# A graph layer on one core: edges first, norm and key projection tile by tile, y kept in place, attention dealt out

## The chip, the cores and the metric

The kernel runs on one core of a Trainium2 chip. It is one program of five instruction streams: TensorE (PE), VectorE (DVE), ScalarE (ACT), GpSimd (POOL) and SyncE (SP), which only starts transfers. The metric is the device time of one execution in microseconds (us); lower is better.

## The reference

1250 nodes with 1024 features, 40000 weighted edges. Everything is float32.

```
xn = layernorm(x)
x  = x + gnn(xn, edges, W, b) + linear_attention(xn, W_qkv, b_qkv)     # 16 heads of 64
x  = x + mixture_of_experts(layernorm(x))                              # 8 experts, top 2

gnn:  c   = w * rsqrt(w_out[src] * w_in[dst])                # sums of the weights by node
      agg = segment_sum(xn[src] * rsqrt(deg_out[src]) * c, dst) * rsqrt(deg_in)
      relu(agg @ W + b)
attention:  pq, pk = elu(q) + 1, elu(k) + 1
            kv = pk^T v (per head);  z = 1 / (pq . sum(pk) + 1e-6);  attn = (pq kv) * z
```

The kernel computes the graph part as A (xn W): y = xn W by tiles, and a dense adjacency A of 1250 x 1250, summed up from the edges.

## The kernel before, in words

The nodes are ten tiles of 125. A float32 product is done as three products of rounded parts: each operand is split into a high part and the low rest (`_hi`, `_lo`), and `three` (line 1250) issues hi x hi, hi x lo, lo x hi; all big matmuls of the trace stand under its lines 1252 to 1254. A weight block is 512 columns wide and comes in eight slices of 128 rows; ScalarE makes the high part (`split_hi`), VectorE the low part (`split_lo`).

The stages are: an opening (norm of the ten tiles, transposes to `xt_hi` and `xt_lo`, and the first edge work); two attention groups `cg`, each with ten key tiles, ten value tiles, and twelve query units `q` (four pairs of heads `j`, three cuts of the 1250 rows); the y product in two halves of the columns, tiles n = 0 to 19; the aggregation A y, the second norm and the router; and the experts. Order is written by hand, engine by engine, with semaphores between.

Three side jobs run through these stages.

- Edge records. VectorE finds for each block of 10 edge columns the place of every record (`places`, line 792), with a count by TensorE (`prefix`, line 1272). GpSimd scatters the records to memory, one transfer per column, 320 in all (line 696), and then loads them sorted (`rl_b`, line 702). The first four blocks are placed in the opening, the others one per two units.
- Adjacency. The sorted records are worked off in 104 groups of four chunks (`chunk_group`, line 1382). For a group VectorE makes two one-hots (line 981, `ohd` and `ohs`) and adds the result to `adj` (line 1000); ScalarE and GpSimd scale one-hots by the weights (`mvt`, lines 539 and 705); TensorE multiplies (lines 1396 and 1404); ScalarE clears the PSUM (line 545). `groups_at` (line 389) says after which slice s of which y tile n a group stands: from tile 2 on, 104 groups over 144 slices.
- Attention. `attend` (line 1321) multiplies the ten tiles of a finished pair with `kvblk`, two tiles at a time; VectorE divides (`attention`, line 890).

All of y goes to memory (`y_d`) and comes back as whole rows after the adjacency is done; it is scaled by the degree and split, and only then can the aggregation start.

Of the kernel before, what the change touches and what calls it, by code (L numbers as in the profile page):

```python
# [5 lines left out]
F32 = mybir.dt.float32  # L6
# [19 lines left out]
QCUT = [0, 418, 834, 1250]  # L26
UNITS = 2 * NT + 3 * PAIRS

# [4 lines left out]
HEADB = 4  # L33
# [6 lines left out]
GT0 = 2  # L40
BW = 132
RB = 4
MAGIC = 1.5 * 2.0**23

CONST = 10
# [45 lines left out]
def build(nc, x, edges_c, w_c, wmain, bqkv, bg, wr_t, wpre, wgate, wpost, out, debug=None):  # L91
    with ExitStack() as ctx:
# [24 lines left out]
        xt_hi = at(A, [128, HC, T], FR, "xt_hi")  # L117
        xt_lo = at(A + 40000, [128, HC, T], FR, "xt_lo")
# [5 lines left out]
        xin = at(WR, [TT, 2, D], F32, "xin")  # L124
        ec = at(WR + 8192, [TT, 2, EC], I32, "ec")
        wc = at(WR + 10752, [TT, EC], F32, "wc")
        tc = at(WR + 12032, [TT, 2, EC], F32, "tc")
        oh_d = at(WR + 14592, [TT, EC, NT], BF16, "oh_d")
        oh_s = at(WR + 20992, [TT, EC, NT], BF16, "oh_s")
        hq = at(WR + 27392, [80, 8, NT], F32, "hq")  # L130
        mask80 = at(WR + 27712, [80, 8, NT], F32, "mask80")
        hs = at(WR + 28032, [80, NT], F32, "hs")
        sel80 = at(WR + 28096, [80, NT], F32, "sel80")
        hsel = at(WR + 28160, [80, NT, NT], F32, "hsel")
        nch = at(WR + 28576, [TT, NB], F32, "nch")
        incl = at(WR + 29088, [TT, NB], F32, "incl")
        base = at(WR + 29600, [TT, NB], F32, "base")
        iotak = at(WR + 30112, [KP, 4], F32, "iotak")
        ge = at(WR + 30144, [KP, 4, NB], F32, "ge")
        offk = at(WR + 31744, [KP, 4], I32, "offk")  # L140
        low_b = at(WR + 32704, [KP, 1], F32, "low_b")
        slot = at(WR + 32736, [KP, 2, 4], F32, "slot")
        woffk = at(WR + 32768, [KP, 1], I32, "woffk")
        trif = at(WR + 31776, [TT, TT], F32, "trif")
        laterf = at(WR + 32288, [TT, BC, BC], F32, "laterf")

        phik = at(WR, [TT, NT, SC], F32, "phik")
# [5 lines left out]
        bq = at(WR + 51072, [128, PAIRS], F32, "bq")  # L153
# [51 lines left out]
        poff = at(A + 80000, [1, NCH], I32, "poff")  # L205
# [4 lines left out]
        yraw = at(RAW, [TT, 4, D], F32, "yraw")  # L210
# [37 lines left out]
        wrt = at(o, [128, HC, NX], F32, "wrt")  # L248
# [22 lines left out]
        x_in = [sem(f"x_in{i}") for i in range(2)]  # L271
# [26 lines left out]
        bias_free = sem("bias_free")  # L298
# [21 lines left out]
        adj_sum = sem("adj_sum")  # L320
        ch_mm = sem("ch_mm")
# [3 lines left out]
        y_in = [sem(f"y_in{i}") for i in range(4)]  # L325
# [72 lines left out]
        def _(sp):  # L398
            def load_group(g, first=False):
                for p in range(4):  # L400
                    if not first:
                        sp.wait_ge(lo_ok, g * 8 + 2 * p - 6)
                    sp.dma_start(raw[:, 2 * p:2 * p + 2, :], wm_v[:, g, 2 * p:2 * p + 2, :]).then_inc(raw_in[p], 16)

            for c in range(2):
                in_two(sp, xin[:, c, :], x_v[:, c, :], x_in[c])
            load_group(0, first=True)
            for i in range(2, NT):
                sp.wait_ge(tr_done, i - 1)
                in_two(sp, xin[:, i % 2, :], x_v[:, i, :], x_in[i % 2])  # L410
# [4 lines left out]
            sp.dma_start(poff[:, :], offs_d.rearrange("(o k) -> o k", o=1)).then_inc(offs_in, 16)  # L415
# [7 lines left out]
            load_group(7)  # L423
            for g in range(2):
                with sp.Fori(0, NT // 2) as it:
                    for c in range(2):
                        sp.wait_ge(g_evac, it * 2 + (g * NT + c + 1))
                        in_two(sp, y_v[:, it * 2 + c, g, :], ty[:, :], y_st[c])

            sp.wait_ge(g_evac, 2 * NT)  # L430
            sp.dma_start(bgb[:, :], bg.partition_broadcast(TT)).then_inc(bg_in, 16)
            for c in range(2):
                sp.wait_ge(y_st[c], 32 * NT)
                sp.wait_ge(sa_st[c], 64)
            for j in range(NT):
                if j >= 4:
                    sp.wait_ge(yl_ok, j - 3)
                in_two(sp, yraw[:, j % 4, :], yt_v[:, j, :], y_in[j % 4])
# [39 lines left out]
        def _(act):  # L478
# [10 lines left out]
            split_hi(0, s0_hi, first=True)  # L489

            def norm_root(i):
                act.wait_ge(var_ok, i + 1)
                act.activation(rstd[:, 0:1], rstd[:, 1:2], ACT.Sqrt).then_inc(std_ok, 1)

            def norm_hi(c, i):
                act.wait_ge(tr_done, i + 1)
                act.copy(xt_hi[:, :, bass.ds(i * TT, TT)].rearrange("p (b h) t -> p b h t", b=2),
                         P[:, 2 * c:2 * c + 2, 0:500].rearrange("p b (h t) -> p b h t", h=4)).then_inc(hi_x, 1)

            norm_root(0)  # L500
            for i in range(1, NT):
                norm_root(i)
                norm_hi((i - 1) % 2, i - 1)
            norm_hi(1, NT - 1)

            for cg in range(HG):
                act.wait_ge(bias_free, cg + 1)
                for k in range(2):
                    act.dma_start(bkv[:, k, :], bqkv[cg * SC + (k + 1) * D:cg * SC + (k + 1) * D + SC].partition_broadcast(TT)).then_inc(bias_in, 16)
                act.dma_start(bq[:, :], bqkv[cg * SC:(cg + 1) * SC].rearrange("(j p) -> p j", p=128),  # L510
                              allow_slow_non_contiguous=True).then_inc(bias_in, 16)
# [12 lines left out]
                act.wait_ge(bias_in, cg * 48 + 48)  # L524
                for q in range(3 * PAIRS):
                    j, n = q // 3, QCUT[q % 3 + 1] - QCUT[q % 3]
# [5 lines left out]
                    act.activation(e_b[:, q % 2, 0:n], P[:, q % 4, 0:n], ACT.Exp, bias=bq[:, j:j + 1]).then_inc(act_step, 1)  # L532
                    act.activation(t_b[:, q % 2, 0:n], P[:, q % 4, 0:n], ACT.Relu, bias=bq[:, j:j + 1]).then_inc(q_evac, 1)
# [13 lines left out]

            act.wait_ge(phiq_ok, 24)
            for n in range(2 * NT):
# [11 lines left out]
                if n >= 1:  # L561
                    act.wait_ge(y_st[(n - 1) % 2], 32 * ((n + 1) // 2))
                act.copy(ty[:, :], P[0:TT, n % 4, :]).then_inc(g_evac, 1)
            act.activation(rstd[:, 0:1], ones[0:TT, 0:1], ACT.Sqrt).then_inc(act_step, 1)

            act.wait_ge(adj_sum, NGR + 2)

            def adj_hi(i, h):
                act.copy(w_hi[:, 5 * h:5 * h + 5, :],
# [1025 lines left out]
```

## Time and profile before

| | us |
|---|---|
| runs, median (lowest to highest) | 1611.13 (1610.2 to 1614.26) |
| profiled execution, own time | 1608.28 |
| its span, first to last instruction | 1606.6 |
| busy PE, DVE, ACT, POOL | 1390.0, 950.3, 437.1, 620.7 |
| mean granted clock of TensorE | 0.919 |

The page gives busy times and shares over the whole span, the chain of work that ended last, and the groups of instructions with the idle time before them. The windows give the same by stage, with the granted clock (1.00 is the full level, 0.50 the low one). In a timeline each row is a start, a length, an engine, a line and an operation; the bracket behind it is the idle time before it and who ended it. Recorded lengths overlap a little; the distance from start to start is the time that an instruction takes in a row of its kind.

### The profile page before, as it was taken

The numbers are of one execution on the slowest core, as the hardware profiler recorded it, in microseconds if no ns is written. First come the engines' busy times: TensorE is split into PE (matmuls) and PEld (weight loads), VectorE is DVE, ScalarE is ACT, GpSimd is POOL, SyncE is SP. The second block draws the span as 40 slices with busy tenths as digits, with TensorE's granted clock in tenths as the row PEclk, the third lists the DMA queues.
The fourth block names the chain that finished last, engine by engine and source line by source line (L and its number), as shares of the span: only waits on it lengthen the run. The fifth ranks groups of instructions, "written<-read, shape, count | busy, mean of one in ns | idle before, by whom it ended". The sixth has DMA issues, their size and how long they took to land.

```text
span 1606.6 us, 22632 instructions
## 1 busy us (share of the span) xinstructions
PE 1390.0 (87%) x7624; PEld 1170.1 (73%) x7624; DVE 950.3 (59%) x1881; ACT 437.1 (27%) x871; POOL 620.7 (39%) x560
## 2 busy tenths in 40 slices
PE   1469989859998869999969999666999999999996
PEld 1358778848778857777757777535897897897894
DVE  7966555645645368898866555595426436436431
ACT  2112011211111215565542000302324324324220
POOL 3588888888888702222211111003022122122210
PEclk9579999979999979999989999656999999999998
DMA  4320221230212230000036334407366566566531
GB/s 136 79 68 4 54 55 19 35 84 3 55 31 41 36 103 21 20 21 21 21 89 179 124 102 136 146 2 216 107 180 199 144 185 200 143 194 195 146 103 34
DMA packets 70381, 149.79 MB, mean 93 GB/s; under 512 B 19734, under 2 KB 30142, under 8 KB 70305
## 3 DMA queue, kind: packets, MB, share of 16 engines
q1 hardware_dynamic: 45400, 108.64, 21.9%
q0 software_dynamic: 22896, 38.65, 11.2%
q10 hardware_dynamic: 2009, 1.51, 0.3%
q8 instruction: 45, 0.74, 0.2%
q14 instruction: 31, 0.25, 0.1%
HBM read 116.19 MB, written 34.82 MB: 94 GB/s over the span
## 4 chain that ended last, share of the span: by engine, by line
PE 74%; DVE 15%; DMA 4%; issue 4%; ACT 1%; ACTq 0%; SPq 0%; POOL 0%; DVEq 0%; POOLq 0%; PEldq 0%
PE P L1252 20%; PE P L1253 20%; PE P L1254 20%; PE P L1404 6%; PE P L1511 2%; DVE s_lo L817 1%; PE P L1457 1%; DMA bq<-bqkv 1%; PE P L1317 1%; DVE hits L1154 1%; DMA yraw<-y_d 1%; DMA attn_d<-sa 1%; PE P L1277 1%; PE P L1396 1%; PE P L1331 1%
## 5 line engine op out<-in xcount | busy, mean ns | idle before, releaser
L696 POOL DMA_INDIRECT rec_d<-rec_b,place_e x320 | 405.8, 1268 | 133.3 <-issue 133.3
L1252 PE MATMUL P<-s_hi,xt_hi 128*125 128x512 f32 x480 | 205.1, 427 | 3.9 <-DVE s_lo L817 3.9
L1253 PE MATMUL P<-s_lo,xt_hi 128*125 128x512 f32 x480 | 192.6, 401 | 0.0
L1254 PE MATMUL P<-s_hi,xt_lo 128*125 128x512 f32 x480 | 192.2, 401 | 0.0
L1252 PE MATMUL P<-ex_hi,s_hi 128*128 128x392 f32 x512 | 176.5, 345 | 5.2 <-PE P L1254 5.2
L1253 PE MATMUL P<-ex_lo,s_hi 128*128 128x392 f32 x512 | 175.0, 342 | 0.0
L1254 PE MATMUL P<-ex_hi,s_lo 128*128 128x392 f32 x512 | 174.4, 341 | 0.0
L753 POOL DMA_INDIRECT out<-arow,places_tok x32 | 41.4, 1293 | 332.4 <-DVE arow L1226 323.5
L705 POOL TENSOR_TENSOR mvt<-ohd,rl_b 128x252 f32<-128x252 bf16 x104 | 64.1, 616 | 198.2 <-DVE ohd L981 198.2
L1215 DVE TENSOR_TENSOR gf<-sg,P 128x392 f32<-128x392 f32 x32 | 18.0, 563 | 200.6 <-ACT sg L631 200.6
L1076 DVE TENSOR_TENSOR s_lo<-raw,s_hi 128x512 fp32r<-128x512 f32 x192 | 121.4, 687 | 0.0
L1404 PE MATMUL P<-mvt,ohs 128*125 128x128 f32 x832 | 117.9, 285 | 2.4 <-ACT mvt L539 0.2
L609 ACT CAST s_hi<-raw 128x512 fp32r<-128x512 f32 x192 | 107.0, 621 | 31.0 <-PEq L1548 28.9
L1254 PEld LDWEIGHTS P<-s_hi,xt_lo 128*125 128x125 f32 x480 | 91.3, 190 | 23.5
L1252 PEld LDWEIGHTS P<-s_hi,xt_hi 128*125 128x125 f32 x480 | 92.0, 192 | 21.0 <-DVE xt_lo L839 4.2
L1253 PEld LDWEIGHTS P<-s_lo,xt_hi 128*125 128x125 f32 x480 | 92.0, 192 | 16.9
L1252 PE MATMUL P<-s_hi,g_hi 128*98 128x512 f32 x256 | 103.6, 405 | 0.3 <-PE P L1254 0.3
L1404 PEld LDWEIGHTS P<-mvt,ohs 128*125 128x125 f32 x832 | 99.5, 189 | 5.6 <-issue 1.0
L1252 PEld LDWEIGHTS P<-ex_hi,s_hi 128*128 128x128 f32 x512 | 96.6, 189 | 8.3 <-issue 8.3
L1253 PE MATMUL P<-s_lo,g_hi 128*98 128x512 f32 x256 | 100.6, 393 | 0.0
L1254 PE MATMUL P<-s_hi,g_lo 128*98 128x512 f32 x256 | 100.4, 392 | 0.0
L539 ACT ACTIVATE mvt<-ohd,rl_b 128x126 f32<-128x126 bf16 x208 | 71.9, 394 | 98.0 <-DVE ohd L981 97.7
(258 smaller groups left out, 2733.2 us busy)
## 6 DMA issues: line engine op xcount, KB each, us to landing
raw<-wmain SPq DMA_DIRECT2D x32, 512.0 KB, 5.4
raw<-wpre SPq DMA_DIRECT2D x32, 512.0 KB, 5.5
raw<-wgate SPq DMA_DIRECT2D x32, 512.0 KB, 4.4
raw<-wpost SPq DMA_DIRECT2D x32, 512.0 KB, 4.8
rec_d<-rec_b,place_e POOLq DMA_INDIRECT x320, 2.6
attn_d<-sa SPq DMA_DIRECT2D x8, 625.0 KB
xin<-x SPq DMA_DIRECT2D x10, 448.0 KB
y_d<-ty SPq DMA_DIRECT2D x20, 224.0 KB
```

What stands on the lines that cost most here:

```text
L539: act.activation(mvt[:, k % 2, c, 0:TT + 1], ohd[:, k % 2, c, 0:TT + 1], ACT.Copy, scale=rl_b[:, k * CG + c, 0:2].bitcast(F32)).then_inc(m ...
L609: act.copy(dst[:, s, :], raw[:, s, :]).then_inc(hi_ok, 1)
L696: pool.indirect_dma_start(out=rec_d, out_offset=bass.IndirectOffsetOnAxis(ap=place_e[:, k:k + 1], axis=0), in_=rec_b[:, k, :].bitcast(F32) ...
L705: nc.gpsimd.tensor_tensor(mvt[:, k % 2, 2:CG, 0:TT + 1], ohd[:, k % 2, 2:CG, 0:TT + 1], rl_b[:, k * CG + 2:(k + 1) * CG, 0:2].bitcast(F32) ...
L753: pool.indirect_dma_start(out=out, out_offset=place(e, a, 1), in_=arow[a][:, :], in_offset=None, bounds_check=T - 1, oob_is_err=False).the ...
L1076: v.tensor_tensor(lo[:, q, :], raw[:, q, :], hi[:, q, :].bitcast(F32), ALU.subtract).then_inc(lo_ok, 1)
L1215: v.tensor_tensor(gf[:, m % 2, :], sg[:, m % 2, :], P[:, 2 + m % 2, 0:CAPR], ALU.mult).then_inc(gf_ok, 1)
L1252: mm(out, lh, rh, start=first, stop=False)
L1253: mm(out, lh, rl_, start=False, stop=False)
L1254: return mm(out, ll, rh, start=False, stop=last)
L1404: ins = mm(flat[0:TT, low:][:, bass.ds(spot[c], 128)], ohs[:, p, c, :], mvt[:, p, c, :], start=False, stop=True, skip_group_check=True)
L1511: ins = nc.tensor.transpose(P[:, h % 2, a * CA:(a + 1) * CA], rows[:, a, h * 128:(h + 1) * 128], ident[0:CA, 0:CA])
```

## The change

It has six parts.

1. Opening. All ten x tiles have a place of their own (where `xt_lo` will be written, tile by tile). VectorE does the statistics of tiles 0 and 1, then all edge work that GpSimd did in part before, and the places of block 0. The norm itself moves to ScalarE (`norm_rows`). Norm, transposes and split of tile i + 1 are issued inside key tile i of the first group. The places of blocks 1 to 31 are spread, one per two units, over both groups.
2. Layout. `xt_hi` and `xt_lo` are stored tile by tile, 128 columns apart, with a zero column behind the 125. The query cuts are 4, 4 and 2 tiles (504, 504, 252 columns).
3. Dealt-out attention. The five parts of a pair are issued between slices of the next pair's query units (`DEALT`); those of the last pair between slices of the next stage (`TAIL`).
4. Biases. Both groups' query biases are loaded once, and the second group's other biases as soon as the first's have been used.
5. y in place. The second half of the columns is split from PSUM straight into `y_hi` and `y_lo`, which take the places of the finished `xt` tiles; the first half still goes to memory and back, in two loads. The degree is applied to the adjacency rows (`adj_hi`, `adj_lo`, one block of 125 columns at a time), not to y.
6. Adjacency. Half of its clearing is done by VectorE in the second group, half by GpSimd after the scatter. Its groups start at tile 12: 104 groups over 56 slices.

```diff
-HEADB = 4
+STATS = [(0, 2), (2, 3), (3, 5), (5, 7), (7, 9), (9, 10)]
-GT0 = 2
+START = 96
+DEALT = [(1, 0), (1, 2), (1, 4), (1, 6), (2, 0)]
+TAIL = [(0, 4), (0, 6), (1, 0), (1, 2), (1, 4)]
...
-        SPOTS = 8 * (2 * NT - GT0)
+        SPOTS = 8 * (2 * NT - 1) - START
         def groups_at(n, s):
-            at_ = 8 * (n - GT0) + s
-            return [k for k in range(NGR) if n >= GT0 and k * SPOTS // NGR == at_]
+            at_ = 8 * n + s - START
+            return [k for k in range(NGR) if k * SPOTS // NGR == at_]
...
+            sp.wait_ge(lo_ok, 8 * NG)
+            for c in range(2):
+                sp.wait_ge(y_st[c], 32 * (NT // 2))
+            in_two(sp, yraw[:, :, :], y_v[:, 0:YB, 0, :], y_in[0])
...
             for cg in range(HG):
                 for i in range(NT):
+                    if cg == 0 and i + 1 < NT:
+                        norm_hi(i + 1)
+                        b = i // 2 + 2
+                        if b < len(STATS):
+                            if i % 2 == 0:
+                                norm_root(b)
+                            else:
+                                norm_rows(b)
                     act.wait_ge(kv_evac, cg * 20 + (i + 1))
...
+                else:
+                    act.copy(y_hi[:, n - NT, SC:], P[0:TT, n % 4, :]).then_inc(yh_ok, 1)
+                    y_high(n - NT)
...
+            for a, b, c in ((ZEROS, 75 * BW, 0), (86 * BW, NB * BW, 0), (75 * BW, 86 * BW, 1)):
+                pool.wait_ge(sa_st[c], 64)
+                nc.gpsimd.memset(adj[:, a:b], 0.0).then_inc(adj_zero, 1)
...
             def places_at(u):
-                if u % 2 == 0 and HEADB + u // 2 < NBLK:
-                    places(HEADB + u // 2)
+                if u % 2 and (u + 1) // 2 < NBLK:
+                    places((u + 1) // 2)
...
+                    if cg == 0 and i + 1 < NT:
+                        b = i // 2 + 2
+                        if i % 2 and b < len(STATS):
+                            row_scales(b)
+                        norm_lo(i + 1)
+                        if i % 2 == 0 and b < len(STATS):
+                            row_stats(b)
+                    places_at(cg * UNITS + i)
...
             dve.wait_ge(adj_sum, 2)
+            dve.wait_ge(adj_zero, 3)
             dve.wait_ge(rl_in, 16)
...
+                    if n > NT and j in (2, 5):
+                        y_low(n - 1 - NT, 1 if j == 2 else 0)
...
+                        if q >= 4 and (q % 3, s) in DEALT:
+                            attend(cg, q // 3 - 1, (DEALT.index((q % 3, s)),))
```

Three places show how instructions stand now. The first is ScalarE in the key tiles of the first group. Before, each tile had one Exp (into `e_b`) and one Relu (into `t_b`):

```order
L518 ACTIVATE e_b<-t_b 125x512 [waits phik_ok,kv_evac]
L519 ACTIVATE t_b<-t_b 125x512
L518 ACTIVATE e_b<-t_b 125x512 [waits phik_ok,kv_evac]
L519 ACTIVATE t_b<-t_b 125x512
L518 ACTIVATE e_b<-t_b 125x512 [waits phik_ok,kv_evac]
```

Now, over two tiles (`xt_hi` is the high part of a transposed tile, `rsx` the roots, `xin` the rows being normalised):

```order
L521 CAST xt_hi<-P 128x8x125 [waits tr_done]
L510 ACT_TABLE_LOAD
L510 ACTIVATE rsx<-mvx 125x2 [waits var_ok]
L553 ACT_TABLE_LOAD [waits phik_ok]
L553 ACTIVATE e_b<-t_b 125x512 [waits kv_evac]
L554 ACTIVATE t_b<-t_b 125x512
L521 CAST xt_hi<-P 128x8x125 [waits tr_done]
L516 ACTIVATE xin<-xin,nbx,rsx 125x1024 [waits nb_ok]
L516 ACTIVATE xin<-xin,nbx,rsx 125x1024
L553 ACTIVATE e_b<-t_b 125x512 [waits phik_ok,kv_evac]
```

The high part of the next tile stands behind the Exp and Relu of this one, which wait for VectorE's evacuation (`kv_evac`).

The second is VectorE at the start of the adjacency build. Before (`rl_in` is the landing of the sorted records, `ch_mm` a group's matmuls):

```order
L975 MEMSET mvt 128x8
L981 TENSOR_TENSOR ohd<-iota,rl_b 128x4x125 [waits rl_in,adj_sum]
L981 TENSOR_TENSOR ohs<-iota,rl_b 128x500
L981 TENSOR_TENSOR ohd<-iota,rl_b 128x4x125
L981 TENSOR_TENSOR ohs<-iota,rl_b 128x500
L993 TENSOR_LOAD woff
L994 ISA
L981 TENSOR_TENSOR ohd<-iota,rl_b 128x4x125 [waits ch_mm]
```

Now:

```order
L1055 MEMSET mvt 128x8
L1062 TENSOR_TENSOR ohd<-iota,rl_b 128x4x125 [waits rl_in,adj_zero,adj_sum]
L1062 TENSOR_TENSOR ohs<-iota,rl_b 128x500
L1062 TENSOR_TENSOR ohd<-iota,rl_b 128x4x125
L1062 TENSOR_TENSOR ohs<-iota,rl_b 128x500
L913 TENSOR_TENSOR s_lo<-raw,s_hi 128x512 [waits hi_ok] x8
L1071 TENSOR_TENSOR y_lo<-P,y_hi 125x512 [waits yh_ok]
L1073 TENSOR_TENSOR y_lo<-yraw,y_hi 125x512 [waits yh_ok]
L1083 TENSOR_LOAD woff
L1084 ISA
L1062 TENSOR_TENSOR ohd<-iota,rl_b 128x4x125 [waits ch_mm]
```

The low part of the last weight block (`s_lo`, needed by tile 10 of y) now stands between the wait for the records and the first group.

The third is TensorE inside the build. Before, behind the last products of a group (`mvt`, `ohs`) one or two slices of y follow:

```order
L1404 ISA [waits mvp_ok]
L1404 MATMUL P<-mvt,ohs 125x128
L1252 MATMUL P<-s_hi,xt_hi 125x512
L1253 MATMUL P<-s_lo,xt_hi 125x512
L1254 MATMUL P<-s_hi,xt_lo 125x512
L1252 MATMUL P<-s_hi,xt_hi 125x512
L1253 MATMUL P<-s_lo,xt_hi 125x512
L1254 MATMUL P<-s_hi,xt_lo 125x512
L1396 ISA [waits ohd_ok,zero_ok]
L1396 MATMUL P<-rl_b,ohd 128x4
```

Now, in most slots, a second group follows the first at once:

```order
L1497 ISA [waits mvp_ok]
L1497 MATMUL P<-mvt,ohs 125x128
L1489 ISA [waits ohd_ok,zero_ok]
L1489 MATMUL P<-rl_b,ohd 128x4
L1489 ISA
```

The slices of y that stood between two groups stand ahead of the first of them.

## Rows read from the trace of the kernel before

**Rows 1.** Windows: stretch; its length; busy us by engine; granted clock; DMA share; GB/s.
```profile
0.00:98.00 98.00, 33.15 (x189) 28.07 (x190) 82.75 (x166) 18.13 (x30) 49.26 (x52) 0.67 0.34 91
593.00:821.00 228.00, 222.02 (x1626) 176.58 (x1626) 193.64 (x310) 134.98 (x328) 62.25 (x102) 0.99 0.07 21
1043.00:1062.00 19.00, 13.92 (x34) 8.11 (x33) 18.60 (x57) 3.01 (x6) 0.00 (x0) 0.52 0.06 23
```

**Rows 2.** Waits of TensorE: us in total, times, longest.
```profile
PE P L1277 <- DVE bkt_oh L789: 28.6, 10, 11.6
...
PE P L1252 <- DVE y_lo L1034: 15.9, 3, 13.7
...
PE P L1389 <- DVE mvt L975: 10.8, 1, 10.8
```

**Rows 3.** Timeline of GpSimd: start, us, engine, line, operation, idle before.
```profile
54.48 1.30 POOL L696 DMA_INDIRECT rec_d<-rec_b,place_e  x1 [36.03 <-issue]
...
556.34 1.21 POOL L696 DMA_INDIRECT rec_d<-rec_b,place_e  x1 [0.30 <-issue]
561.50 0.61 POOL L702 DMA_DIRECT2D rl_b<-rec_d  x1 [3.96 <-DMA rec_d<-rec_b,place_e]
```

**Rows 4.** Timeline of ScalarE, first weights.
```profile
10.83 1.14 ACT L487 CAST s_hi<-raw 128x512 fp32r<-128x512 f32 x2 [6.74 <-DMA raw<-wmain]
```

**Rows 5.** Timeline of VectorE in the opening.
```profile
10.24 2.18 DVE L768 TENSOR_SCALAR tc<-tc 125x320 f32<-125x320 f32 x1
...
19.00 0.69 DVE L776 SCALAR_TENSOR_TENSOR bkt<-tc 125x320 bf16<-125x320 f32 x1
...
23.01 3.48 DVE L779 TENSOR_TENSOR oh_d<-iota,tc 125x3200 bf16<-125x3200 f32 x1
...
48.07 0.25 DVE L796 COPY upto<-P 125x100 f32<-125x100 f32 x1
...
53.20 0.17 DVE L811 SCALAR_TENSOR_TENSOR place_e<-pk 125x10 int32<-125x10 f32 x1
```

**Rows 6.** Groups by line: count | busy us, mean ns of one | idle before.
```profile
L823 DVE BATCH_NORM_STATS2 stats<-xin 125x6 f32<-125x512 f32 x20 | 12.7, 678 | 0.0
...
L518 ACT ACTIVATE e_b<-t_b 125x512 f32<-125x512 f32 x20 | 12.6, 632 | 118.2 <-DVE t_b L918 118.1
...
L839 DVE TENSOR_TENSOR xt_lo<-P,xt_hi 128x1000 fp32r<-128x1000 f32 x10 | 11.9, 1192 | 0.0
...
L497 ACT CAST xt_hi<-P 128x1000 fp32r<-128x1000 f32 x10 | 9.8, 982 | 2.2 <-PE P L1261 2.2
...
L518 ACT ACT_TABLE_LOAD x1 | 1.3, 1283 | 20.2 <-DVE t_b L918 20.2
...
L715 POOL MEMSET vo<- 125x1200 f32 x1 | 1.1, 1098 | 7.5 <-DVE xt L1049 7.5
```

**Rows 7.** Timeline of TensorE, one slice and one group; transposes after two aggregations.
```profile
600.29 0.40 PE L1252 MATMUL P<-s_hi,xt_hi 128*125 128x512 f32 x1
...
601.00 0.26 PE L1396 MATMUL P<-rl_b,ohd 128*128 128x4 bf16 x4
...
601.99 0.47 PE L1252 MATMUL P<-s_hi,xt_hi 128*125 128x512 f32 x1
...
876.83 1.04 PE L1450 MATMUL P<-ident,at 125*128 125x125 f32 x8
```

**Rows 8.** Timeline of TensorE, first value tile and first y tile.
```profile
165.70 0.77 PE L1252 MATMUL P<-s_hi,xt_hi 128*125 128x512 f32 x1
...
568.32 0.78 PE L1252 MATMUL P<-s_hi,xt_hi 128*125 128x512 f32 x1
```

**Rows 9.** Timeline of VectorE in the adjacency build.
```profile
610.18 0.69 DVE L981 TENSOR_TENSOR ohs<-iota,rl_b 128x500 f32<-128x500 f32 x1
...
611.38 0.69 DVE L1000 TENSOR_TENSOR adj<-adj,P 125x528 f32 x1
612.00 0.69 DVE L981 TENSOR_TENSOR ohs<-iota,rl_b 128x500 f32<-128x500 f32 x1
```

More of the change, by code:

```diff
@@ L39 @@
 KP = NCH // 4
-GT0 = 2
+START = 96
 BW = 132
 RB = 4
+ZEROS = 46 * BW
+YB = 8
 MAGIC = 1.5 * 2.0**23
-CONST = 10
+CONST = 11
 NX = 8
@@ L133, in build @@
[L133 to L142, printed above, removed]
@@ new lines, in build @@
+        low_b = at(WR + 29952, [KP, 1], F32, "low_b")
+        slot = at(WR + 29984, [KP, 2, 4], F32, "slot")
+        woffk = at(WR + 30016, [KP, 1], I32, "woffk")
+        trif = at(WR + 29024, [TT, TT], F32, "trif")
+        laterf = at(WR + 29536, [TT, BC, BC], F32, "laterf")
+        statx = at(WR + 30048, [TT, NT, 2, 6], F32, "statx")
+        mvx = at(WR + 30528, [TT, NT, 2], F32, "mvx")
+        rsx = at(WR + 30624, [TT, NT], F32, "rsx")
+        nbx = at(WR + 30688, [TT, NT], F32, "nbx")
@@ L268, in build @@
         h2_d = dram("h2_d", [T, D])
-        x_in = [sem(f"x_in{i}") for i in range(2)]
+        x_in = [sem(f"x_in{i}") for i in range(NT)]
         edges_in = sem("edges_in")
@@ L324, in build @@
         nsc_ok = sem("nsc_ok")
-        y_in = [sem(f"y_in{i}") for i in range(4)]
+        y_in = [sem(f"y_in{i}") for i in range(2)]
         yh_ok = sem("yh_ok")
@@ L398, in _, with load_part @@
         def _(sp):
+            def load_part(g, p, first=False):
+                if not first:
+                    sp.wait_ge(lo_ok, g * 8 + 2 * p - 6)
+                sp.dma_start(raw[:, 2 * p:2 * p + 2, :], wm_v[:, g, 2 * p:2 * p + 2, :]).then_inc(raw_in[p], 16)
             def load_group(g, first=False):
                 for p in range(4):
[L401 to L406, printed above, removed]
+                    load_part(g, p, first)
+            for i in range(3):
+                in_two(sp, xin[:, i, :], x_v[:, i, :], x_in[i])
             load_group(0, first=True)
-            for i in range(2, NT):
-                sp.wait_ge(tr_done, i - 1)
-                in_two(sp, xin[:, i % 2, :], x_v[:, i, :], x_in[i % 2])
+            for i in range(3, NT):
+                in_two(sp, xin[:, i, :], x_v[:, i, :], x_in[i])
             sp.wait_ge(gstep, 2)
@@ L592, in _ @@
             root(0)
-            with act.Fori(0, NT - 1) as i:
+            with act.Fori(0, NT - 2) as i:
+                for h in range(2):
+                    adj_hi_half(i + 2, h, i * 2 + (h + 3))
                 h2_out(i)
                 root(i + 1)
+            h2_out(NT - 2)
+            root(NT - 1)
             h2_out(NT - 1)
@@ new lines, in _ @@
+            steps.then(v.tensor_reduce(iotak[:, :], ge[:, :, :], X, ALU.add))
+            places(0)
+            steps.then(v.tensor_scalar(low_b[:, :], iotak[:, 0:1], float(NB - CG), None, ALU.min))
+            steps.then(v.tensor_scalar(slot[:, 0, :], iotak[:, :], float(NB - 1), low_b[:, 0:1], ALU.min, ALU.subtract))
+            steps.then(v.tensor_scalar(slot[:, 1, :], slot[:, 0, :], 2.0, float(512 - 2 * BW), ALU.is_ge, ALU.mult))
+            v.scalar_tensor_tensor(out=offk[:, :], in0=slot[:, 0, :], scalar=float(BW), in1=slot[:, 1, :], op0=ALU.mult, op1=ALU.add)
@@ L1284, in _, with prefix_at @@
                start=True, stop=True).then_inc(graph_mm, 1)
-            for i in range(1, NT):
-                if i >= 2:
-                    pe.wait_ge(lo_x, i - 1)
-                norm_transposes(i % 2, i)
-                if i == 2 or (i >= 3 and i % 2):
-                    prefix((i - 1) // 2)
-            pe.wait_ge(lo_x, NT)
-            def prefix_at(u):
-                if u % 2 and HEADB + (u + 1) // 2 < NBLK:
-                    prefix(HEADB + (u + 1) // 2)
+            prefix(0)
+            def prefix_at(u, s):
+                if u % 2 == 0 and s == 4 and u // 2 + 1 < NBLK:
+                    prefix(u // 2 + 1)
             def row_tile(out, i, g, first, last, between=None):
@@ L1324, in attend @@
                     pe.wait_ge(kvblk_ok, cg * 8 + 8)
-                for gg in range(5):
+                for gg in units:
                     u = 5 * j + gg
@@ L1356, in _ @@
                 for q in range(3 * PAIRS):
-                    j, a = q // 3, QCUT[q % 3]
-                    n = QCUT[q % 3 + 1] - a
+                    j, cut = q // 3, slice(QCUT[q % 3], QCUT[q % 3 + 1])
+                    m = cut.stop - cut.start
                     if q < 4:
```

388 lines of the change are left out of this document (212 added, 176 removed).

## The prediction

> **What bounds the kernel now.** I read the windows by stage first, then the waits of TensorE, then the timelines around the places where it stands still. The reader should see three kinds of stretch. In the opening, until 98 us, TensorE is busy for 33 of 98 us and VectorE for 83 [rows 1]: VectorE normalises tile after tile, and the first projection starts behind it. In the two attention stages TensorE is nearly full, with holes at the hand-overs; the longest, 11.6 us [rows 2], is the wait for the second group's bias rows. From 593 to 821 us, where the y product and the adjacency build are interleaved, TensorE is busy for 222 of 228 us at a granted clock of 0.99 [rows 1]. Ahead of that stretch it waits 10.8 us for the clearing of the adjacency, behind it 15.9 us for y to come back [rows 2]. The scatter of edge records on GpSimd is a second line: 320 records from 54.5 to 557 us, back to back, 1.57 us apart [rows 3]. It is hidden before, because the first reader, the adjacency build, starts only at 591 us.
>
> My sum is a chain of four dates: the first record, the records ready, the adjacency build, the first aggregation.
>
> **1. Opening.** The row statistics of two tiles now come ahead of the edge work, so VectorE starts it when two x tiles are in. The trace does not show their landing; the weights queued behind them land at 10.8 [rows 4]; I take 8.5, plus 2.9 us for statistics and scales: 11.4 instead of 9.9. The edge arithmetic (six passes over 320 columns) took until 19, since most ran beside GpSimd's own passes over the same records: 2.18 us for one that is no wider than the 0.69 us one after them [rows 5]. Those GpSimd passes move to VectorE. I take about 0.45 us for each: 3 us less the 9 of before, then two one-hots of 3.4, six record passes of 0.4, and as before the counts, the bucket bases and `places` (5.3 us, from 48.07 to 53.37 [rows 5]). The first place is ready at 37 instead of 53.3. Bounds: 35, and 46 if the passes stay as slow as beside GpSimd.
>
> TensorE's first key projection then starts at 40 instead of 98. But its ten tiles no longer find ready operands. Each pair goes round a ring between ScalarE and VectorE, in program order on both: table switch and root 1.5, Exp and Relu 1.3, high part 1.0, low part 1.2, `places` 5.3, evacuation 0.7, Exp and Relu 1.3, high part 1.0, low part 1.2, statistics of two tiles 3.1 [rows 5, 6]; in all 17.5 us. TensorE itself needs 15 for two tiles (2 x 8 x 0.71, two sets of transposes at 1.04 [rows 7], and a prefix that I put at 1.5). So the ring sets the pace, 8.7 us a tile, and the values stage starts at about 120 instead of 165.7 [rows 8]: 45 us earlier, not 58.
>
> **2. Records.** With the pace of the ring, `places` comes every 17.5 us, but GpSimd empties a block in 15.7. It starts early, starves through the first five blocks, and meets block 6 at about 143. From there it is bound by itself: 26 x 15.7 gives 552. The load of the records goes out 4 us after that [rows 3], and beside it GpSimd now clears 7,128 columns of the adjacency: at the 1.1 us that 1,200 columns take [rows 6], 6.5 us. VectorE can go on at 563 (bounds 554, if no block starves, and 571). That is 4 us ahead of the same point before.
>
> **3. TensorE's way to tile 10.** VectorE's wait for the records stands ahead of its low-part split of the last weight group. So tile 10 of the y product cannot start before them, although the adjacency build starts only at tile 12. On its own line TensorE is there at 120 plus the 402.6 us between the two starts [rows 8], less 11.6 for the bias wait, less about 5 for attention that is dealt between projections (it waits for less, but three times per group `places` stands ahead of the evacuation that it needs, 4.5 us each), plus ten tiles of 5.7 and the rest of attention 2: 565. The cut of the queries in 504, 504 and 252 columns adds 40 columns to 5,000, under 1 us per group if cost goes by columns; I take 0, at most 5. The two lines meet: tile 10 starts at 566. Tiles 10 and 11 take 11.4 and some 1.5 us of low clock after the wait: 579. On ScalarE, y's other half comes back only after that split (571) and a 2 MB load (I take 9.5, bounds 6 and 15), and ScalarE's copies stand ahead of its first two scaled one-hots. I take 583 for the first group.
>
> **4. Adjacency build.** 104 groups in 56 slots instead of 144. Before, TensorE was the bound. Now it needs 56 x 0.71 + 104 x 0.99 = 143 us [rows 7], but VectorE three passes per group, 1.82 us from one to the next where nothing holds it [rows 9]: 189. Fourteen y low parts at 0.65 and register loads every fourth group (I take 4) make 202. ScalarE has two scaled one-hots and a clearing, 1.3 us a group, and two y copies per tile; the hand-over from sum to clearing to next group leaves about 0.4 us free by my count, so VectorE is the bound. The stage ends at 785 instead of 827. What is late next: sums of the degrees, two roots, and the first scaled rows, about 5.5 us, as long as tile 19 on TensorE beside it. The first aggregation starts at 791.
>
> **5. Behind it.** Scaling by the degree moves from y to the adjacency rows: ten passes of 125 columns on ScalarE and VectorE each per tile, about 3 us, beside 14 us of TensorE. I cost it at nothing; if uncovered it would be 3 us for each of ten tiles. From there I leave the trace as it is. Before, the transposes after two aggregations start at 876.8 [rows 7]; two aggregations are 120 matmuls of 0.237, so an unhindered start would have been 848.4. Gain: 848.4 - 791 = 57 us. The profiled execution's span of 1606.6 (own time 1608.3) becomes 1549.6 (1551.3); against the median, 1611.1 - 57 = 1554. I write 1553.
>
> **Rivals.**
> A. Clock, in part: the build leaves TensorE busy 143 of 202 us, 70%. From 1043 to 1062, where it also waits for VectorE between short groups, it is busy 73% at a granted clock of 0.52; at 97% it has 0.99 [rows 1]. Against it: that stretch began at the low level, this one begins after two dense tiles, and at the low level TensorE would be full and rise again. Half of the stage low: at the low level a slot of two groups takes at most 2 x (0.71 + 1.98) = 5.4, 2.75 us a group, so 2.28 on average instead of 1.94: +35, 1588. The Trainium skill, "TensorE: Matmul & The Clock Gate", section "A second HAM failure mode: psum-queue depth-cycling", says that short idle moments between groups of matmuls can be frequent enough for the clock to swing between its two levels, and throughput then falls though the bursts run at the high one; by it this case would be the rule here, and rows 1 show it for one stretch and not for the other.
> B. The slower end: the whole build at the low level, 48 slots of 5.4 and 8 of 3.4, 286 us: +84, 1637. It decides from 2.5 us a group (57/104 = 0.55 above 1.94). For it, the same row; against it, that a full TensorE got the high level back each time.
> C. Late front: the ring takes over 20 us per pair, or the dealt attention waits as long as before: tile 10 at 590, time 1578. For it: VectorE has about 13.6 of 17.5 us of work in the ring and waits in order.
> D. Early front: GpSimd does not starve, records at 554, TensorE there as early: 1543.
> That y in place doesn't do what it says (ScalarE waits for the half that still travels, as TensorE did for 13.7 us [rows 2]) would cost about 10 us once and lies in the forecast's own range.
>
> **How the numbers follow.** Forecast 0.60, its own range 1538 to 1570; A 0.15, B 0.05, C 0.12, D 0.08. The range for 8 in 10 goes from D's lower side to A: 1536 to 1592. A measurement of this kernel tells 0.3%, about 5 us, from no change. All cases but B are faster, so faster 0.94; of B's 0.05 most is slower: slower 0.04, same 0.02.
>
> **What would show it.** First record near 38 us, first projection near 40, key tiles 8 to 9 us apart; scatter ending near 552 and TensorE idle or just arriving at tile 10 when it does; the build from about 583 to 785 with VectorE over 95% busy, TensorE near 70%, clock near 1.0; no wait of TensorE for y above 2 us; about 758 us from the first aggregation to the end, as before. I am wrong if TensorE, and not GpSimd or VectorE, sets the date of tile 10 by more than 10 us, if a group in the build takes over 2.1 us, or if the clock there is below 0.9.

## The result and the profile after

The changed kernel takes 1586.97 us (median; 1582.94 to 1587.2) against 1612.26 us: a ratio of 0.984, 95% interval 0.982 to 0.986. It is faster, as forecast, but by 25 us (1.6%) and not by 57. The profiled execution of it lasts 1586.87 us, its span 1585.2 against 1606.6.

The windows by stage, as in [rows 1]: stretch, its length, busy time of TensorE, its weight loads, VectorE, ScalarE and GpSimd, granted clock, DMA share, GB/s.

```profile
0.00:98.00 98.00, 57.28 (x325) 46.69 (x325) 76.08 (x162) 35.90 (x45) 42.66 (x50) 1.00 0.46 116
588.00:817.00 229.00, 199.29 (x1413) 156.64 (x1414) 199.33 (x322) 131.95 (x324) 62.07 (x102) 0.97 0.01 4
```

The opening is denser: TensorE is busy for 57 of the first 98 us, where it was 33. But the adjacency build, with 56 slices beside it where there were 139, still takes 229 us, and now neither TensorE nor VectorE fills it.

The timeline of GpSimd, as in [rows 3]: the first record, the last, the load of the records and the clearing beside it.

```profile
42.81 1.28 POOL L749 DMA_INDIRECT rec_d<-rec_b,place_e  x1 [36.03 <-issue]
...
556.55 1.21 POOL L749 DMA_INDIRECT rec_d<-rec_b,place_e  x1 [0.30 <-issue]
559.76 0.61 POOL L755 DMA_DIRECT2D rl_b<-rec_d  x1 [2.00 <-DMA rec_d<-rec_b,place_e]
560.36 6.13 POOL L760 MEMSET adj<- 125x3828 f32 x3
```

The timeline of TensorE at the dates that the prediction gives, as in [rows 8]: first key projection, first value tile, last matmul of y's tile 9, tile 10, first group of the build, its long matmuls, the first aggregation.

```profile
44.63 0.76 PE L1334 MATMUL P<-s_hi,xt_hi 128*125 128x512 f32 x1 [8.35 <-DVE s_lo L913]
...
123.77 0.47 PE L1334 MATMUL P<-s_hi,xt_hi 128*125 128x512 f32 x1 [0.30 <-DVE s_lo L913]
...
557.27 0.40 PE L1336 MATMUL P<-s_hi,xt_lo 128*125 128x512 f32 x1
570.60 0.76 PE L1334 MATMUL P<-s_hi,xt_hi 128*125 128x512 f32 x1 [12.93 <-DVE s_lo L913]
...
585.49 0.25 PE L1489 MATMUL P<-rl_b,ohd 128*128 128x4 bf16 x4
588.21 1.13 PE L1497 MATMUL P<-mvt,ohs 128*125 128x128 f32 x8 [2.47 <-ACT mvt L581]
...
822.87 0.47 PE L1334 MATMUL P<-y_hi,w_hi 125*125 125x512 f32 x1 [0.41 <-DVE w_lo L1120]
```

The waits of TensorE and of VectorE (us in total, times, longest), to set beside [rows 2]. The 13.7 us for y to come back are gone; what is new stands in the build.

```profile
PE P L1334 <- DVE s_lo L913: 28.4, 5, 12.9
PE P L1489 <- DVE ohd L1062: 14.8, 20, 1.1
...
PE P L1413 <- DVE sa L975: 12.4, 4, 3.2
...
PE P L1489 <- ACT P L587: 6.8, 17, 1.1
DVE ohd L1062 <- PE P L1497: 26.7, 38, 2.0
```

**Where the build loses its time.** VectorE is busy for 199 us, as the sum had it (202). It also waits 27 us for groups to end on TensorE, and TensorE waits in turn. The reason stands in neither list of waits. It is in the answers for the line in which TensorE loads the 16 spot registers of four groups (line 1410 before, line 1505 after; duration least/median/most in ns, first and last start), and for the two lines of the matmuls whose place a register gives:

```profile
L1410 PEldq TENSOR_LOAD <-poff x26: 1101/1106/1687, 576.5 to 817.1; - x26
L1505 PEldq TENSOR_LOAD <-poff x26: 1101/1105/1291, 580.9 to 807.0; - x26
L1489 PEldq FUSED_REGOPS  x416: 46/46/46, 582.7 to 815.4; - x139
L1497 PEldq FUSED_REGOPS  x416: 46/46/46, 588.1 to 816.0; - x139
```

26 loads of 1.1 us are 28.7 us of TensorE's own sequence, and 832 small register operations another 38 us; two more operations behind each load (line 1506) add 0.3 us each time. None of it counts as busy. The timeline of TensorE around one load, with VectorE's one-hot for that group (736.84) and the next but one (741.69):

```profile
736.84 0.67 DVE L1062 TENSOR_TENSOR ohd<-iota,rl_b 128x500 bf16<-128x500 f32 x1
737.08 0.55 PE L1489 MATMUL P<-rl_b,ohd 128*128 128x4 bf16 x4
737.68 1.13 PE L1497 MATMUL P<-mvt,ohs 128*125 128x128 f32 x8
739.91 0.55 PE L1489 MATMUL P<-rl_b,ohd 128*128 128x4 bf16 x4 [1.10 <-DVE ohd L1062]
740.51 1.13 PE L1497 MATMUL P<-mvt,ohs 128*125 128x128 f32 x8
741.69 0.68 DVE L1062 TENSOR_TENSOR ohd<-iota,rl_b 128x500 bf16<-128x500 f32 x1 [0.93 <-PE P L1497]
```

Ahead of 739.91 TensorE stands for 1.10 us. The one-hot that the row names as releaser was ready at 737.51, over 2 us earlier. In the trace the load itself lasts from 738.12 to 739.22; it starts beside the last long matmuls, which end at 738.81. Behind it come the two operations of line 1506, until 739.65, and at 739.81 the first operation of the group itself. So 0.4 us of the stall are the load and 0.7 us what follows it; that the two add up to a load's length is chance. The group then ends late, and VectorE, which may write a one-hot only when the group two before it has ended, stands for 0.93 us.

### The profile page after: what moved, and what is told of

Read it like the earlier page. It is cut to its first block, busy times and chain, and to the rows that moved or that the text cites. A ratio compares the mean times of both kernels' runs of the same rounds, so it can differ in the third digit from the quotient of the medians.

```text
span 1585.2 us, 23040 instructions
## 1 busy us (share of the span) xinstructions
PE 1399.3 (88%) x7624; PEld 1162.8 (73%) x7624; DVE 936.0 (59%) x1945; ACT 478.4 (30%) x980; POOL 620.3 (39%) x558
## 4 chain that ended last, share of the span: by engine, by line
PE 51%; POOL 21%; issue 13%; DVE 11%; ACT 3%; DMA 2%; POOLq 0%; DVEq 0%; SPq 0%
POOL rec_d L749 20%; PE P L1334 13%; PE P L1335 13%; PE P L1336 13%; PE P L1497 5%; DVE ohd L1062 2%; PE P L1489 2%; PE P L1606 2%; PE P L1552 1%; DVE hits L1236 1%; ACT mvt L581 1%; DVE adj L1090 1%; DMA yraw<-y_d 1%; PE P L1545 1%; DVE ohs L1062 1%
## 5 line engine op out<-in xcount | busy, mean ns | idle before, releaser
L1497 PE MATMUL P<-mvt,ohs 128*125 128x128 f32 x832 | 121.4, 291 | 7.2 <-ACT mvt L581 2.5
L1062 DVE TENSOR_TENSOR ohd<-iota,rl_b 128x500 bf16<-128x500 f32 x104 | 70.8, 681 | 83.4 <-POOL adj L760 54.5
```

What stands on the lines that cost most here:

```text
L1062: v.tensor_tensor(oh[:, k % 2, :, 0:TT], iota[:, None, :].broadcast_to([128, CG, TT]), rl_b[:, k * CG:(k + 1) * CG, a:a + 1].broadcast_to( ...
L1497: ins = mm(flat[0:TT, low:][:, bass.ds(spot[c], 128)], ohs[:, p, c, :], mvt[:, p, c, :], start=False, stop=True, skip_group_check=True)
```

## Experiments

Ratios are medians against the kernel before on the same chip. The changed kernel has 1587.0. The kernel before has 1609 to 1613 from one chip to another, so a difference between two experiments can be off by some 3 us. The length of a build is taken from its first long matmul to the last sum on VectorE: 229.5 us in the changed kernel.

**1. The load elsewhere.** The load goes behind the fourth group; only the first one stays where it was.

```diff
-    if k % RB == 0:
-        spot[:] = spots_of(k)
     chunk_group(k, ...)
+    if k % RB == RB - 1 and k + 1 < NGR:
+        spot[:] = spots_of(k + 1)
```

> One edit to the changed kernel: TensorE loads the 16 spot registers of the next four groups right behind the fourth group's last matmul, and no longer right ahead of the first group's first. The trace of the changed kernel shows 26 such loads of 1.10 us, and in the build stage TensorE stands for about 1.1 us ahead of every fourth group. Theory 1 (the register load is what lengthens the loop): it then runs beside the last group's matmuls, VectorE's waits for group ends in the build fall from 28.8 us to under 12, and the time falls by 15 to 25 us, to about 1567. Theory 2 (two one-hot buffers make a loop without slack, and the load is only one of its disturbances): a fall of 3 to 12 us, to about 1579. Theory 3 (TensorE's clock, 0.87 to 0.97 in parts of the stage): no change, 1587.

Measured: 1589.1 us, ratio 0.985 (0.981 to 0.990): no change. TensorE now stands ahead of the slice instead (11.4 us in 13 waits), and VectorE's waits grew to 37 us. The profiled execution took 1594.2 us at a granted clock of 0.92 in the build, where the changed kernel has 0.97, so part of that growth may be the clock's. So this run doesn't hide the loads, and does not say what they cost.

**2. A third one-hot buffer.** Both one-hots come ahead of the sum and wait for one group earlier. ScalarE and GpSimd, whose `mvt` keeps two buffers, get a wait for the group two before.

```diff
-    dve.wait_ge(ch_mm, k + 1)
-    one_hot(k + 2, 5, ohd, ohd_ok)
+    dve.wait_ge(ch_mm, k)
+    one_hot(k + 2, 5, ohd_of, ohd_ok)   # buffer k % 3
+    one_hot(k + 2, 6, ohs_of, ohs_ok)
+    dve.wait_ge(ch_mm, k + 1)
     ...                                  # the sum
-    one_hot(k + 2, 6, ohs, ohs_ok)
```

> The changed kernel with a third buffer for the two one-hots of a group, and both one-hots of group k+2 ahead of the sum of group k on VectorE, so that a one-hot waits for group k-1 and not for group k. Everything else stands. Theory 1 (register load) and theory 2 (loop without slack) both say that VectorE no longer waits for group ends: build from 231 us to about 205, time down by 22 to 28, to about 1562. Told apart from theory 1 by the loads, which still take 1.1 us each here: if only a shorter load could help, the gain stays under 8 us. Theory 3 (clock): no change or some us slower, 1585 to 1592.

Measured: 1573.5 us, 0.977 (0.973 to 0.981): half of what was expected. Window of the build, and what TensorE waits for in it:

```profile
587.30:803.30 216.00, 192.00 (x1416) 154.62 (x1417) 195.12 (x323) 139.85 (x325) 76.61 (x102) 0.97 0.01 4
PE P L1502 <- issue: 14.0, 21, 1.2
```

The build is 13.5 us shorter and TensorE has become its bound: 192 us busy, 14 us "issue", which in these rows are the loads with the operations behind them, and some 10 us of other waits. VectorE still waits 20 us for groups to end, now ahead of the sum. Buffers decouple the two engines; they don't take TensorE's own work away.

**3. The split ahead of the wait.**

```diff
+    split_lo(7, s0_hi, s0_lo)
     dve.wait_ge(adj_zero, 3)
     dve.wait_ge(rl_in, 16)
     ...
-        if n == NT - 1:
-            split_lo(7, s0_hi, s0_lo, (j,))
```

> The changed kernel with one move: VectorE's low-part split of the last weight group goes ahead of its wait for the records and the clearing. Step 3 of the prediction says that tile 10 of the y product stands only for that order. Then tile 10 starts at about 558 us instead of 570.6, the first group's long matmuls at about 575 instead of 588, and the time falls by 10 to 14 us, to about 1575. Rival: the first group waits for records and for y to come back in any case, and TensorE only waits 12 us later; then the gain stays under 4 us.

Measured: 1575.9 us, 0.978 (0.974 to 0.982): the time is as expected, the long matmuls come 3 us later than that. Timeline of TensorE at tile 10 and at the first group:

```profile
557.93 0.47 PE L1333 MATMUL P<-s_hi,xt_hi 128*125 128x512 f32 x1 [0.30 <-DVE s_lo L913]
...
577.82 2.06 PE L1496 MATMUL P<-mvt,ohs 128*125 128x128 f32 x8 [6.16 <-ACT mvt L581]
```

Tile 10 stood only for the order on VectorE. The last 6 us ahead of the first group are now y's: ScalarE waits for the reload before it scales the one-hots.

**4. All three.**

> All three edits in one: early register load, third one-hot buffers, split ahead of the wait. If the start of the build (about 13 us) and its length (about 26 us) are two separate losses, they add up: about 1547 us, which is 3.9% to 4.2% under the kernel before. If the earlier start only runs into another wait (records, y coming back), about 1560.

Measured: 1560.6 us, 0.968 (0.964 to 0.972). That is 26.4 us under the changed kernel; edits 2 and 3 alone sum to 24.6. So start and length of the build are separate losses. The 1547 expected for that case counted 26 us for the length, of which edit 2 gives 13.5; that the other number, 1560, came out doesn't speak for its reason.

**5. Loads left out.**

```diff
-    if k % RB == 0:
+    if k == 0:
         spot[:] = spots_of(k)
```

> The changed kernel with 25 of TensorE's 26 spot-register loads left out: all groups use the first four groups' spots, so the adjacency sums are placed elsewhere; the amount of work is otherwise the same. Moving the load did not help (it blocked the slice instead), so its full cost is measured by leaving it out. Theory 1 (the loads, 26 times 1.10 us, lie in the loop in which VectorE waits for TensorE): build from 230 us to about 203, time to about 1560. Theory 2 (TensorE's groups start cold, 0.55 us for the four narrow matmuls and the long ones 0.6 us after them, where before the change half of them had 0.25 and 0.11; the loads are one part): 8 to 18 us, about 1574. If VectorE's own order was the bound, nothing.

Measured: 1555.5 us, 0.966 (0.964 to 0.968). The build, and VectorE's waits in it:

```profile
589.90:789.40 199.50, 165.36 (x1416) 133.95 (x1417) 195.14 (x323) 131.95 (x324) 62.32 (x102) 0.98 0.01 4
DVE ohd L1062 <- PE P L1497: 4.3, 3, 2.9
```

199.5 us instead of 229.5, and VectorE is the bound at 98%. The trace showed one thing more: since the registers no longer change, their arithmetic was left out too (16 operations on each line instead of 416), and the four narrow matmuls of a group together take 0.25 us in 103 of 104 groups.

**6. Fixed places**, no register at all: the two `bass.ds(spot[c], ...)` become constants.

> The changed kernel with fixed places in PSUM for all groups: no spot-register load and no register arithmetic ahead of TensorE's matmuls (sums are placed elsewhere, that part of the computation is left out). Theory 2a (a cold group is slow because TensorE works out 12 register places per group only after its wait): the four narrow matmuls take about 0.25 us in all groups, VectorE's waits vanish, build about 202, time about 1557. Theory 2b (a cold group is slow for its weight loads, places have nothing to do with it): the narrow ones stay at 0.55, and the time comes to the same as with the loads left out, within 4 us.

Measured: 1555.0 us, 0.966 (0.964 to 0.968), the same as 5. By then 5 had no arithmetic left either, so this run doesn't part 2a from 2b; the next does.

**7. Arithmetic without loads.** `reg_load` only for k = 0, the values taken anew for every four groups.

> The changed kernel without 25 of the 26 spot-register loads, but with the register arithmetic for every group as before (all groups use the first four groups' values, so that sums are placed elsewhere). With loads and most of the arithmetic left out the time was 1555.5, 31.5 us lower. Theory L (the loads, 26 times 1.10 = 28.7 us, one after another in the loop): nearly all of it comes back here too, 1556 to 1562. Theory A (the arithmetic, 832 small register operations of 46 ns, 38 us, which no longer run ahead of the matmuls): over half of the gain is gone, 1571 to 1582.

Measured: 1568.0 us, 0.975 (0.973 to 0.977), between the two theories. The build:

```profile
588.30:799.10 210.80, 196.07 (x1416) 154.79 (x1417) 199.21 (x323) 132.27 (x325) 62.28 (x102) 0.98 0.01 4
```

By the medians the loads are worth 19.0 us and the arithmetic 12.5; by the builds (229.5, 210.8, 199.5) 18.7 and 11.3. The arithmetic is also what makes a group "cold", as the expectation of experiment 5 calls it: with it the four narrow matmuls take over 0.5 us in 61 of 104 groups, without it in none. There are eight operations a group, not the twelve of experiment 6's expectation. In the group at 739.91 they start 124 ns apart, and each narrow matmul 0.10 us behind its own.

**8. Eight groups a load** (`RB = 8`), on top of edits 2 and 3.

> Third one-hot buffers and the split ahead of the wait, and the registers loaded for eight groups at a time on TensorE and VectorE: 13 loads instead of 26. With four at a time, the three-buffer kernel's build took 216 us, TensorE being busy 192 us and standing 14 us for loads: TensorE is its bound. If a load's time doesn't depend much on its length: 13 times 1.1 less, about 12 us, on top of the two edits' sum (1587 - 13.5 - 11): about 1550. If a load of 32 registers takes twice as long: no change, 1562.

Measured: 1576.9 us, 0.980 (0.976 to 0.983): slower than experiment 4, which has four groups a load (1560.6; edits 2 and 3 alone were not run together). The load's rows, of this run and (4 registers, VectorE) of the changed kernel:

```profile
L1517 PEldq TENSOR_LOAD <-poff x13: 2127/2131/2317, 563.8 to 791.3; - x13
L1083 DVEq TENSOR_LOAD <-woff x26: 339/343/594, 586.7 to 807.9; - x26
```

4, 16 and 32 registers take 0.34, 1.10 and 2.13 us: 64 ns for each further register. So longer loads save next to nothing (13 of 2.13 us against 26 of 1.10) and stand in one piece. The build:

```profile
575.90:811.40 235.50, 202.77 (x1416) 164.71 (x1417) 194.92 (x322) 139.69 (x325) 76.71 (x102) 0.90 0.01 4
```

Ahead of its groups TensorE stands for 31 us, in waits of up to 3.2 us; in experiment 4 it was 17. But the granted clock is 0.90 here and 0.96 there, with TensorE busy for 203 and 190 us. No run parts the two.

**9. Loads behind a slice.** One number: `START = 96` becomes 100, so that 104 groups go two by two on 52 slots.

> The changed kernel with one number changed: the adjacency build starts 4 slots later, so that 104 groups go two by two on 52 slots, and every register load (each fourth group) stands right behind a slice of three matmuls. In the changed kernel's trace a load in front of a slot's second group keeps TensorE idle for 1.05 to 1.10 us, one right behind a slice for 0.36 to 0.40. Theory of exposed loads: about 13 loads cost 0.7 us less, minus at most 2.8 us for the later start: 1579 to 1583. If it isn't the loads, the four slots come on top: 1588 to 1591.

Measured: 1576.0 us, 0.980 (0.978 to 0.982). The direction is that of the loads, the gain 3 to 7 us more than expected of them; the build's granted clock is 1.00 here and 0.97 in the changed kernel, which may be the rest, but no run parts the two.

```profile
587.80:809.30 221.50, 200.50 (x1404) 154.98 (x1405) 198.50 (x322) 132.33 (x324) 62.09 (x102) 1.00 0.01 4
```

**10. A late first record.**

```diff
-    pool.wait_ge(place_ok, b + 1)
+    pool.wait_ge(place_ok, max(b + 1, 2))
```

> The changed kernel with GpSimd's first record held back until the second block's places are there, about 64 us instead of 42.8. Nothing else moves. The two blocks then lie ready, so it loses less than it waits: the scatter ends about 570 instead of 558. If the records set the date of tile 10, as the prediction has it, the time grows by as much, 11 to 13 us, to about 1599. If TensorE's own line (which arrives at 557.5) or the return of y sets it, under 4 us.

Measured: 1603.3 us, 0.996 (0.994 to 0.998): 16 us more, where 11 to 13 were expected. The last record starts at 570.73 instead of 556.55, tile 10 at 584.78 instead of 570.60. All 14 us of delay arrive there, so the records set that date.

```profile
570.73 1.20 POOL L749 DMA_INDIRECT rec_d<-rec_b,place_e  x1 [0.30 <-issue]
...
584.78 0.76 PE L1334 MATMUL P<-s_hi,xt_hi 128*125 128x512 f32 x1 [28.08 <-DVE s_lo L913]
```

**11. Attention in one piece.** The five parts of the last pair, too, go behind one slice of the next stage (not shown).

```diff
-    if q >= 4 and (q % 3, s) in DEALT:
-        attend(cg, q // 3 - 1, (DEALT.index((q % 3, s)),))
+    if q >= 4 and (q % 3, s) == (1, 0):
+        attend(cg, q // 3 - 1)
```

> The changed kernel with the attention of a pair no longer dealt out over the projection's slices: all five units of a pair run behind slice 0 of the next pair's second part, those of the last pair behind slice 4 of the next stage's first tile. TensorE then waits at every unit for the one before to be evacuated; the kernel before waited 20 us there in all, the changed one waits 12.4. If the records set the date of tile 10, TensorE's 13 us of slack in front of it covers that: 1587, within 4 us. If dealing has shortened the path that counts: 1592 to 1602.

Measured: 1602.9 us, 0.996 (0.994 to 0.997): 16 us more, and not covered. TensorE's waits for attention, VectorE's first one-hot, and tile 10:

```profile
PE P L1413 <- DVE sa L975: 29.6, 10, 6.5
567.95 0.68 DVE L1062 TENSOR_TENSOR ohd<-iota,rl_b 128x500 bf16<-128x500 f32 x1 [32.34 <-POOL adj L760]
...
587.12 0.47 PE L1334 MATMUL P<-s_hi,xt_hi 128*125 128x512 f32 x1 [0.30 <-DVE s_lo L913]
```

The records were there at 568. TensorE reached tile 10 only at 587, on its own line and nearly without a wait: 29 us later than the 557.5 of the changed kernel. Of these 29 us, 17 stand in the wait for attention (29.6 us instead of 12.4), and 10 in TensorE's own busy time, at a granted clock of 0.95 on that way instead of 0.97. 13 us were slack, and 16 us are what the time lost. This bunching is not quite the order of before, so 29 us is not exactly what the change gained by dealing.

**12. The kernel before without its loads.** The edit of 5, on the kernel before.

> The kernel before with 25 of its 26 spot-register loads left out, and with them most of the register arithmetic (all groups use the first four groups' spots; sums are placed elsewhere). The same edit took 31.5 us from the changed kernel. In the trace of before the loads hardly show as idle time (TensorE stands 4 us in all from 593 to 817), but its 222 busy us less 126 slices of 0.70 leave 1.29 for a group, where the shortest spacing in the same stretch is 0.99. Theory 1 (hidden before: slices between the groups let TensorE's queue run ahead, and the change exposed the loads): under 6 us, 1603 to 1611. Theory 2 (the price stood in the kernel before as well, as groups of 1.29 instead of 0.99, and could be read there): 104 times 0.30, 20 to 31 us, 1578 to 1589.

Measured: 1593.2 us, 0.988 (0.986 to 0.990), 19 us less: between the two theories, next to the second. A stretch of its build, to set beside [rows 1]:

```profile
593.00:801.00 208.00, 205.39 (x1602) 166.09 (x1603) 189.84 (x315) 133.18 (x324) 61.65 (x101) 0.99 0.07 21
```

So most of the price stood in the kernel before; the change raised it from 19 to 31 us (by the builds, from 18.5 to 30).

**13. Edits 2, 3 and 9 together.**

> Third one-hot buffers, split ahead of the wait for the records, and the build started 4 slots later (52 slots of two groups). Sum of the two first edits: 1587 less 13.5 less 11 = 1562; the later start costs nothing here, since TensorE stands for the first scaled one-hots about as long, and hides 0.7 us of some loads: about 1552. If TensorE's sum of work is the bound and a load in any place costs it the same: 1562.

Measured: 1554.8 us, ratio to before 0.967 (0.965 to 0.968): 3.4% under the kernel before and about 2% under the changed one, with all loads in place. The build:

```profile
576.70:787.60 210.90, 193.83 (x1404) 153.67 (x1405) 194.51 (x322) 139.84 (x325) 82.01 (x102) 0.98 0.01 4
PE P L1501 <- issue: 9.9, 24, 0.5
```

No load stands exposed for more than 0.5 us now. About 11 us lie between this build and the 199.5 of experiment 5.

## Why the prediction was wrong

By its dates, in the profiled execution:

| date, us | forecast | measured |
|---|---|---|
| first record | 37 | 42.8 |
| first key projection | 40 | 44.6 |
| first value tile | 120 | 123.8 |
| last record | about 552 | 558 |
| VectorE goes on | 563 | 566.6 |
| TensorE at tile 10 by its own line | 565 | 557.5 |
| tile 10 | 566 | 570.6 |
| first group | 583 | 585.5 |
| build ends | 785 | 817 |
| first aggregation | 791 | 822.9 |
| from there to the end | 758 | 762.3 |

**The step that failed is the fourth, "Adjacency build".** It forecast 202 us and the stage took 231. It took the longer of two sums: VectorE's 202, with TensorE's 143 hidden beside it and 0.4 us free in the hand-over. VectorE's sum held (199 us busy). TensorE was busy for 199 us, not 143, besides loads that don't count as busy; and VectorE's wait for groups to end on TensorE, which the step puts at nothing, took 26.7 us in 38 waits. With that a group takes 2.2 us (229.5 over 104), above the 2.1 that the prediction gives as a sign of being wrong.

Its term for TensorE was 104 groups of 0.99, taken from the one spacing in [rows 7], the shortest kind. The stage itself contradicted it. Windows of the kernel before, its stretch in [rows 1], for the first matmul of a slice and for the eight long ones of a group (busy time and count on TensorE, then its weight loads):

```profile
593.00:821.00 228.00, 62.97 (x139) 26.10 (x139) 0.99 0.07 21
...
593.00:821.00 228.00, 114.44 (x808) 96.66 (x808) 0.99 0.07 21
```

There were 139 slices (the expectation of experiment 12 says 126, which is too few) and 101 groups. 222 busy us less 139 times 0.71 leave 1.22 us a group; with 0.99 the stretch would have come to 199. In the changed kernel, with 56 slices and 104 groups, the same working gives 1.53. Most of the difference is the register loads and their arithmetic: experiment 12 shows 19 us of it before the change, experiments 5 and 7 show 31 us after it, 19 for the loads and 12 for the arithmetic. Without them a group in the kernel before still takes 1.09 (137 slices and 99 groups in experiment 12's stretch); no run shows what that rest is.

The better price alone wouldn't have moved the forecast: 56 slices and 104 groups of 1.22 are 167 us, still under VectorE's 202. The second error of that step, and the one that decides, is the sentence that the hand-over leaves 0.4 us free. A load of 1.1 us in every fourth group is more than that, so the two engines wait for each other by turns. VectorE as the bound (1.82 us a group [rows 9], 202 us in all) was the right sum for the kernel without loads and arithmetic: that build takes 199.5 us and the kernel 1555 us, near the 1553 forecast.

**The dates before the build** came within 6 us, but for TensorE's own line. GpSimd started 6 us late: on VectorE the passes up to the one-hots took 4.7 us where the sum had 3, the six record passes 4.3 where it had 2.4, and the statistics of a third tile stood between. It paused ahead of three blocks and not of five; the records bound, as forecast, and experiment 10 shows it. TensorE's own line was 8 us earlier than the sum, though it started 4 us later; the sum had 5 us for the dealt attention, and experiment 11 shows that in one piece it costs 29 more. That the order on VectorE holds up tile 10 was right: experiment 3 gives back 11 us.

**The ring** between ScalarE and VectorE was right: two key tiles every 17 us (17.5 forecast), 8.5 us a tile.

**Rival A, the clock**, is not the cause, although its 1588 lies next to the measured 1587: that is coincidence. Behind its start the build has two dips, and no row near 0.52:

```profile
637.00:657.00 20.00, 17.40 (x117) 13.57 (x116) 16.85 (x29) 11.30 (x29) 5.40 (x9) 0.91 0.00 1
687.00:707.00 20.00, 18.10 (x120) 14.34 (x118) 15.64 (x26) 9.86 (x25) 4.87 (x8) 0.87 0.01 2
707.00:777.00 70.00, 61.11 (x444) 47.89 (x444) 63.09 (x102) 40.95 (x102) 19.75 (x33) 1.00 0.00 1
```

Experiment 5, at 0.98 where the changed kernel has 0.97, is 30 us shorter in the build, and experiment 9, at 1.00, still takes 221.5 us there, only 8 less. So most of the loss is not the clock's. The Trainium skill, "TensorE: Matmul & The Clock Gate", section "A second HAM failure mode: psum-queue depth-cycling", tells of short idle moments between groups of matmuls that make the clock swing between its two levels. The two dips, at 0.91 and 0.87, agree with that.

**y in place** did what it says: TensorE no longer waits for y ahead of the aggregation (what is left of the reload is the 2.5 us ahead of the first group, by way of ScalarE), and of the 21.4 us that the profiled executions differ by, about 15 lie between the last group and the first two aggregations (35 us, where they were 50).

**The rest** took 4 us more than forecast; no run was made on that.

## What to carry to other kernels

Check a price against the stage it comes from: count times duration for every kind of work in a stretch must give its busy time, and where 23 of 222 us are missing, the price is a best case. It can also change with the order: a group took 1.22 us of TensorE where slices stood between most groups, and 1.53 where they go mostly two by two. Loads and arithmetic of registers count as neither busy nor waiting, so look at the answer for their lines before an engine is called free. Where two engines hand work to and fro with two buffers, the longer of their two sums is a lower bound and no forecast: a stall on one of them comes back as a wait on the other, and a third buffer helps only until the slower engine's own sum is full.

## What was not expected of the hardware

Register loads take time by the register: 343 ns for 4, 1105 for 16, 2131 for 32. Each register operation ahead of a matmul takes 46 ns, and in the group at 739.91 one follows the other after 124 ns; with them four narrow matmuls of 4 columns often take 0.55 us, without them 0.25. A stall for a load and what follows it shows in the list of waits under another name, here that of a one-hot that had been ready for over 2 us.
